# Router, scatters and expert products of a four-layer block: work spread over steps, second expert phase in split fp32r

## The diff under test

- The second router's first half: its logits are computed in parts (three blocks, then one block per period) and copied out by ScalarE; its steps on VectorE lie in later periods, its ranks in period 16, its 16 scatters in periods 16 to 19. All of the second half's logits are computed in attention as well. TensorE no longer waits there for the router's sums.
- In both expert phases the second half's 16 scatters each wait for one more tile to be done.
- TensorE gets products of the identity with itself, written to a bank that isn't read, ahead of some of its waits.
- In expert phase 2 each fp32 operand is split into a high part rounded to fp32r and the rest, and a product is the sum of three: high with high, high with low, low with high. The gate and up weights are split in attention's last periods, the down weights (loaded over the gate weights) in the first two steps, the activations by ScalarE (high) and VectorE (low) in each step. Tiles are loaded four ahead in place of three.

```diff
@@ -599,7 +601,7 @@
                     value_or_gate(it + 1, 3)
                     if it == ROUTED_AT:
                         pe.wait_ge(tl.xl_ready, now(it - 1))
-                        pe_logits(pe, m, xTh, xTl, 0, psY[:, 0])
+                        pe_logits(pe, m, xTh, xTl, 0, psY[:, 0]).then_inc(m.lg_ready, 1)
                     rms_spread(it)
...
                 for piece in (squares_half, rms_transposed_half, rms_spread_half, project_out_half, tail_half):
                     for h in range(2):
+                        if piece is tail_half:
+                            pe_warm(pe, ident, psB[:, 0, 0:P], WARM_TAIL[h])
                         piece(h)
                     if piece is rms_spread_half:
                         pe.wait_ge(tl.xl_ready, now(LAST - 1 + tl.turn0))
                         pe_logits(pe, m, xTh, xTl, 1, psV[:, 1], slice(0, 2))
                     if piece is project_out_half:
                         pe_logits(pe, m, xTh, xTl, 1, psV[:, 1], slice(2, 4))
+                pe_warm(pe, ident, psB[:, 0, 0:P], WARM_TAIL[2])
...
+    def gates_in(self, QS, KS):
+        flat = [a[:].rearrange("p s c -> p (s c)") for a in (QS, KS)]
+        self.gh, self.gl = [a[:, 0:KD * GCOLS].rearrange("p (k c) -> p k c", k=KD) for a in flat]
+        self.xh, self.xl = [a[:, KD * GCOLS:KD * GCOLS + 2 * D].rearrange("p (r c) -> p r c", r=2) for a in flat]
+        self.down_raw = self.gu[0:FK, :, 0:DCOLS]
+
+    def gate_piece(self, j):
+        k, part = divmod(j, GPIECES // KD)
+        n = GCOLS * KD // GPIECES
+        return k, slice(part * n, (part + 1) * n)
+
+    def gate_high(self, act, j):
+        k, cols = self.gate_piece(j)
+        act.activation(self.gh[:, k, cols], self.gu[:, k, cols], ACT.Copy).then_inc(self.gh_done, 1)
+
+    def gate_low(self, dve, j):
+        k, cols = self.gate_piece(j)
+        dve.wait_ge(self.gh_done, j + 1)
+        dve.tensor_tensor(self.gl[:, k, cols], self.gu[:, k, cols], self.gh[:, k, cols].bitcast(F32), ALU.subtract)\
+           .then_inc(self.gl_done, 1)
+
+    def down_load(self, sp, k):
+        sp.wait_ge(self.gl_done, (k + 1) * GPIECES // KD)
+        sp.dma_start(self.down_raw[:, k], self.wd_in_dram[k * FK:(k + 1) * FK, 0:DCOLS]).then_inc(self.raw_in, 16)
...
-RANKS_AT = 3
+RANKS_AT, FIRST_SENT = 2, 2
+WARM_TAIL, WARM_HEAD = (3, 4, 12), (4, 8)
+GCOLS, DCOLS, GPIECES = NE * 2 * FH, (NE - 1) * 2 * FH + D, 8
...
+def pe_warm(pe, ident, out, n):
+
+    for _ in range(n):
+        pe.matmul(out, ident[:], ident[:], start=True, stop=True, skip_group_check=True)
...
-    if part.stop == NTH:
-        mm.then_inc(m.lg_ready, 1)
+    return mm
...
+        if self.turn == 0:
+            dve.wait_ge(m.lg_ready, self.h + 1)
...
+    split = last
+    ranks_at = RANKS_AT + split
...
+        if split:
+            wdh, wdl = sb("wdh", [FK, 2, DCOLS], F32R), sb("wdl", [FK, 2, DCOLS], F32R)
+            hTh, hTl = sb("hTh", [FK, 2, 2 * P], F32R), sb("hTl", [FK, 2, 2 * P], F32R)
+        else:
+            wd = sb("wd", [FK, 2, DCOLS])
+            xt = sb("xt", [P, 2, D])
+            hT = sb("hT", [FK, 2, 2 * P])
...
+                LOAD_AHEAD = 4 if split else 3
+                for s in range(-LOAD_AHEAD, STEPS):
+                    if 0 <= s + LOAD_AHEAD < G:
+                        load(s + LOAD_AHEAD)
...
-                for h in range(1 - FIRST_HALF_HERE, 2):
-                    for i in range(TH):
-                        for c in range(2):
-                            pool_scatter(pool, m, xn, turn, h, i, c)
+                for i in range(TH):
+                    for c in range(2):
+                        pool.wait_ge(hid_done, tiles(FIRST_SENT + 2 * i + c) + 1)
+                        pool_scatter(pool, m, xn, turn, 1, i, c)
...
                     pe.wait_ge(xt_done, g)
+                    if split:
+                        pe.wait_ge(xlow_done, j)
...
+                    for w in (m.gh, m.gl):
+                        for k in range(KD):
+                            pe.matmul(psG[:, g % 2, 0:2 * FH], m.xh[:, g % 2, k * P:(k + 1) * P], w[:, k, bass.ds(e, 2 * FH)],
+                                      start=k == 0 and w is m.gh, stop=False)
+                    pe.wait_ge(xlow_done, j + 1)
                     for k in range(KD):
-                        mm = pe.matmul(psG[:, g % 2, 0:2 * FH], xt[:, g % 2, k * P:(k + 1) * P], m.gu[:, k, bass.ds(e, 2 * FH)],
-                                       start=k == 0, stop=k == KD - 1)
+                        mm = pe.matmul(psG[:, g % 2, 0:2 * FH], m.xl[:, g % 2, k * P:(k + 1) * P], m.gh[:, k, bass.ds(e, 2 * FH)],
+                                       start=False, stop=k == KD - 1)
                     mm.then_inc(gu_done, 1)
...
+                    if split:
+                        if j >= 2:
+                            pe.wait_ge(hlow_done, j - 1)
...
                     pe.wait_ge(hT_done, g + 1)
+                    if g >= 2:
+                        pe.wait_ge(y_done, g - 1)
+                    if split:
+                        if j < 2:
+                            pe.wait_ge(m.dl_done, KD)
+                        for w in (wdh, wdl):
+                            for k in range(2):
+                                pe.matmul(psY[:, g % 2, 0:D], hTh[:, g % 2, k * P:(k + 1) * P], w[:, k, bass.ds(e, D)],
+                                          start=k == 0 and w is wdh, stop=False)
+                        pe.wait_ge(hlow_done, j + 1)
+                        for k in range(2):
+                            mm = pe.matmul(psY[:, g % 2, 0:D], hTl[:, g % 2, k * P:(k + 1) * P], wdh[:, k, bass.ds(e, D)],
+                                           start=False, stop=k == 1)
+                        mm.then_inc(dn_done, 1)
+                        return
...
-                pe_logits(pe, m, xTh, xTl, 1, psL, EARLY_LOGITS)
+                if not last:
+                    pe_logits(pe, m, xTh, xTl, 1, bank[1][:, 1], slice(TPC, NTH)).then_inc(m.lg_ready, 1)
+                pe_warm(pe, ident, psX[:, 0:P], WARM_HEAD[turn])
                 x_transposed(0)
                 for s in range(STEPS):
                     if s < G:
                         gate_up(s)
-                    if s == RANKS_AT:
+                    if s == ranks_at:
                         pe_ranks(pe, m, turn, 1, psZ[:, P:2 * P])
+                    if split and s + 1 < G:
+                        x_transposed(s + 1)
                     if 0 <= s - 1 < G:
                         hid_transposed(s - 1)
-                    if s + 1 < G:
+                    if not split and s + 1 < G:
                         x_transposed(s + 1)
                     if 0 <= s - 2 < G:
                         down(s - 2)
...
+                def hidden_high(j):
+                    g = tiles(j)
+                    act.wait_ge(th_done, g + 1)
+                    act.wait_ge(dn_done, g - 1)
+                    act.activation(hTh[:, g % 2], psH[0:FK, g % 2, 0:2 * P], ACT.Copy).then_inc(hT_done, 1)
...
-                act_ratio(act, m, turn, 0)
+                if not last:
+                    act_ratio(act, m, turn, 0)
                 x_out(0)
                 for s in range(STEPS):
                     if s < G:
                         silu(s)
+                    if split and s < KD:
+                        act.wait_ge(m.raw_in, 16 * KD)
+                        act.activation(wdh[:, s], m.down_raw[:, s], ACT.Copy).then_inc(m.dh_done, 1)
                     if s + 1 < G:
                         x_out(s + 1)
+                    if split and 0 <= s - 1 < G:
+                        hidden_high(s - 1)
                     if 0 <= s - 2 < G:
                         y_copy(s - 2)
...
+                def x_low(j):
+                    g = tiles(j)
+                    dve.wait_ge(xt_done, g + 1)
+                    dve.wait_ge(gu_done, g - 1)
+                    dve.tensor_tensor(m.xl[:, g % 2], psX[:, 0:D], m.xh[:, g % 2].bitcast(F32), ALU.subtract).then_inc(xlow_done, 1)
+
+                def down_low(k):
+                    dve.wait_ge(m.dh_done, k + 1)
+                    dve.tensor_tensor(wdl[:, k], m.down_raw[:, k], wdh[:, k].bitcast(F32), ALU.subtract).then_inc(m.dl_done, 1)
+
+                    if split:
+                        dve.wait_ge(hT_done, g + 1)
+                        dve.wait_ge(dn_done, g - 1)
+                        dve.tensor_tensor(hTl[:, g % 2], psH[0:FK, g % 2, 0:2 * P], hTh[:, g % 2].bitcast(F32), ALU.subtract)\
+                           .then_inc(hlow_done, 1)
+                        return
...
-                first.shares()
-                second.take(psL)
+                if last:
+                    second.n = TAKEN
+                else:
+                    first.shares()
+                    second.take(bank[1][:, 1])
+                if split:
+                    x_low(0)
                 for s in range(STEPS):
                     if s < G:
                         hidden(s)
```

(166 more changed lines are left out.)

16 lines of the change are left out of this document (6 added, 10 removed).

## The computation

```python
def _L0_ffn_ref(x, gate_up_proj, down_proj, router_w):   # 8 experts, H = 176, top 2
    logits = h @ router_w.T
    probs = jax.nn.softmax(logits.astype(jnp.float32), axis=-1)
    vals, idx = lax.top_k(probs, TOP_K)
    vals = vals / vals.sum(axis=-1, keepdims=True)
    combine = combine.at[jnp.arange(T)[:, None], idx].add(vals)
    def step(acc, per_expert):
        gup, dp, cw = per_expert
        gate, up = jnp.split(h @ gup.T, 2, axis=-1)
        y = jax.nn.silu(gate) * up @ dp.T
        return (acc + cw[:, None].astype(acc.dtype) * y, None)
...
x = x + _L0_attn_a_ref(_layernorm(x, axis=-1), ...)
x = x + _L0_ffn_ref(_layernorm(x, axis=-1), ...)
x = x + _L0_attn_b_ref(_layernorm(x, axis=-1), ...)   # 16 heads of 16, window 128, 16 persistent keys
x = x + _L0_ffn_ref(_layernorm(x, axis=-1), ...)
```

## Where the time went without the edit

| | us |
|---|---|
| time before, median of 3 (range) | 904.51 (901.53 to 910.78) |
| profiled execution, its own time / its span | 902.99 / 900.9 |
| TensorE busy (share of the span) | 704.5 (78%) |
| VectorE / ScalarE / GpSimd busy | 500.7 / 288.8 / 292.9 |
| mean granted TensorE clock | 0.847 of full speed |
| second router's last 32 logit products, first start to last start | 720.27 to 726.88 |
| expert phase 2, first gate product to last | 728.3 to about 870 |

### Its profile

One profiled execution on the slowest core, in us unless ns is written; L12 is line 12 of the kernel. 1 busy time (PEld: TensorE's weight loads), 2 busy tenths in 40 slices (PEclk: granted clock), 3 DMA queues, 4 the chain that ended last, 5 costly groups with the idle time before them and its releaser, 6 DMA issues. The chain is left out here.

```text
span 900.9 us, 14252 instructions
## 1 busy us (share of the span) xinstructions
PE 704.5 (78%) x4791; PEld 532.3 (59%) x4791; DVE 500.7 (56%) x1086; ACT 288.8 (32%) x570; POOL 292.9 (33%) x356
## 2 busy tenths in 40 slices
PE   1158989898456769898859999998888598699970
PEld 1145767676354547665647887787766366466750
DVE  5738597969952322255476687773874334122433
ACT  1004233333102224343313355551435223243430
POOL 1400111110360393242244444441357504203305
PEclk9998889987566979999755799996899759799995
DMA  9900000000025533336275155541401154334534
GB/s 311 323 0 1 1 0 1 1 1 0 1 81 128 158 106 104 119 118 156 74 106 82 27 73 72 73 62 12 72 27 37 36 122 137 97 100 126 174 111 134
DMA packets 63226, 75.66 MB, mean 84 GB/s; under 512 B 9410, under 2 KB 57930, under 8 KB 62550
## 3 DMA queue, kind: packets, MB, share of 16 engines
q1 hardware_dynamic: 54998, 56.14, 25.2%
q0 software_dynamic: 6144, 16.79, 6.2%
q10 hardware_dynamic: 2016, 1.84, 1.6%
HBM read 33.43 MB, written 28.57 MB: 69 GB/s over the span
## 5 line engine op out<-in xcount | busy, mean ns | idle before, releaser
L1378 PE MATMUL bank<-f_wgu,f_xt 128*128 x368 | 140.2, 507 | 31.4 <-issue 21.6
L1478 DVE TENSOR_TENSOR f_hid<-f_act_g,bank 128x176 f32<-128x176 f32 x92 | 31.0, 337 | 172.4 <-ACT f_act_g L1444 154.9
L1378 PEld LDWEIGHTS bank<-f_wgu,f_xt 128*128 128x128 f32 x368 | 69.8, 203 | 69.9 <-issue 47.3
L1185 POOL DMA_INDIRECT back<-ys,f_slots x64 | 63.1, 986 | 134.0 <-DMA ys<-f_yout 99.6
L1400 PE MATMUL bank<-f_wd,f_hT 88*128 x368 | 97.9, 390 | 2.4 <-DMA f_wd<-in_wd 2.4
L1173 POOL DMA_INDIRECT xs<-xn,f_slots x64 | 64.3, 1005 | 86.6 <-DVE f_slots L1142 69.5
L2229 ACT ACTIVATE b_prob<-bank 128x1024 f32<-128x1024 f32 x60 | 61.5, 1026 | 66.4 <-PE bank L2029 63.4
L1908 POOL TENSOR_SCALAR_AFFINE_SELECT b_prob<-b_prob 128x512 f32<-128x512 f32 x60 | 38.1, 635 | 108.1 <-ACT b_prob L2229 107.9
L1400 PEld LDWEIGHTS bank<-f_wd,f_hT 88*128 88x128 f32 x368 | 65.5, 198 | 8.7 <-issue 2.6
L2310 DVE COPY_PREDICATED bank<-b_later,bank 128x512 f32<-128x512 int32 x60 | 41.5, 692 | 42.2 <-PE bank L1999 31.1
L1444 ACT ACTIVATE f_act_g<-bank 128x176 f32<-128x176 f32 x92 | 29.3, 318 | 100.9 <-PE bank L1378 86.3
(11 more groups left out here) (352 smaller groups left out, 1580.6 us busy)
## 6 DMA issues: line engine op xcount, KB each, us to landing
f_xin<-xs SPq DMA_DIRECT2D x92, 128.0 KB
ys<-f_yout SPq DMA_DIRECT2D x92, 128.0 KB
xs<-f_zero SPq DMA_DIRECT2D x2, 2944.0 KB, 21.5
f_wd<-in_wd SPq DMA_DIRECT2D x4, 935.0 KB
b_QS<-b_qh SPq DMA_DIRECT2D x28, 128.0 KB
f_wgu<-in_wgu SPq DMA_DIRECT2D x2, 1408.0 KB, 8.6
b_KS<-b_kh SPq DMA_DIRECT2D x21, 128.0 KB, 5.2
x_tok<-in_x SPq DMA_DIRECT2D x4, 512.0 KB, 5.8
```

The costliest lines, as they stand in the source:

```text
L1185: pool.indirect_dma_start(back[:, n % GB, e], None, m.ys[h], bass.IndirectOffsetOnAxis(m.slots[:, h, e, i:i + 1], 0)).then_inc(m.got[n % G ...
L1378: mm = pe.matmul(psG[:, g % 2, 0:2 * FH], xt[:, g % 2, k * P:(k + 1) * P], m.gu[:, k, bass.ds(e, 2 * FH)], start=k == 0, stop=k == KD - 1)
```

## Timing with the edit

Faster: a run takes 4.2% less time than it did.

The changed kernel takes 865.12 us (861.05 to 868.63, 4 runs) against 903.02 us (897.43 to 910.78): a ratio of 0.9584, 95% interval 0.9531 to 0.9638, or some 38 us less. The profiled execution took 861.05 us, with a span of 859.3 us and a mean granted clock of 0.871.

What follows compares the result with a forecast made beforehand. TensorE was taken to set the pace where the change acts, partly at half clock. Terms 8 + 5 - 3 + 18 - 5 + 4 + 15 = 42 us gave about 862; 858 us was likeliest, several being cautious, range 836 to 882.

Steps and rivals of the forecast that it cites:

- the term that the forecast held to be the largest: Second expert phase: splitting products into fp32r takes a tile from 2.49 to 2.1 us, 18 us over 46 tiles.
- The scatter burst starves the other engines; spreading recovers 15 us over both phases: Both expert phases: one scatter per tile recovers most of the time lost at the bursts of 16, 15 us.
- one idle piece of 8.45 us put down to "issue": Second expert phase: TensorE stands 8.45 us during the scatter burst; with the slow clock about 10 us go there.
- Attention's router runs at half clock; spreading it gives 8 us: Attention: 20 us at mean clock 0.62 return to 1.00 with logits spread and no router wait, about 8 us.
- The second half's logits leave the path and give 5 us, identity products and gate weights' splitting cost 3: Logits of 720.3 to 727.1 us fill attention's gaps, gaining 5 us; gate splitting and identity products cost perhaps 3.
- A tile falls from 2.49 to 2.1 us, 18 us over 46 tiles, less 5 for the down weights, plus 4 at the start: Second expert phase: fp32r gains 18 us, down weights' splitting costs about 5, less half-clock time at the start returns 4.
- The way to a slower kernel that the forecast named: Split phase: gate-to-gate round at 3.2 us a tile loses 33 us, ending near 913 us; slower by over 1%: 0.03.
- the split's 17: Expert phase 2: the fp32r split gives 17 us net, from 18 - 5 + 4.

## Review

### Why the prediction was right, and where its steps were off

The kernel went from 903.02 to 865.12 us, where 858 us was forecast, in a range of 836 to 882. The main cause is the spreading of the scatters. With only the wait that holds each scatter back taken out of the changed kernel, it took 890.24 us, and each expert phase was 13 us longer (154.1 for 141.2 us, 142.5 for 129.5). With only that wait put into the kernel before, it took 887.09 us against 907.29 us, and the phases were 10.1 and 9.7 us shorter. Most of the rest, about 11 us, is the router's first half no longer in attention's middle: put back, the kernel took 878.83 us. The split fp32r products, the term that the forecast held to be the largest, net nothing that can be measured: with plain fp32 products the kernel took 867.34 us.

- **The scatter burst starves the other engines; spreading recovers 15 us over both phases.** The mechanism was right, the size too small: 18 us alone on the old kernel, about 26 us in the changed one (a ratio of 0.9868 to the kernel before in place of 0.9584). The forecast had counted one idle piece of 8.45 us put down to "issue", and some slow clock. In the run with the burst ScalarE stood 7.5 and 5.9 us for a releaser named only "remote", and VectorE 13.7 us and TensorE 12.0 us behind it. With half-clock products on either side, a burst costs more than its longest gap. ScalarE's second wait was for the silu of a tile whose gate products had ended 13 us earlier, so it wasn't data from TensorE. The Trainium skill, "Runtime: NRT & Kernel Launch", section "Instruction fetch mechanics", says that each sequencer fetches its instructions in 16 KiB blocks over a DMA queue of its own. That the scatters delayed such a fetch is a guess that the trace doesn't bear out: no transfer of an instruction queue is recorded from 742 to 770 us in that run. What holds the engines stays open; that the burst does is shown twice.

- **Attention's router runs at half clock; spreading it gives 8 us.** Right mechanism, size too small. The stage fell from 262.8 to 244.4 us, and 16.0 of these 18.4 us lie in one piece of its middle, from the 36th to the 41st of its exponentials, which took 36.9 us before and 20.9 after. The 8 us came from one stretch of 20 us at a clock of 0.62; but the clock was at 0.50 from 615 us on already, in the stretch before it, and TensorE waited there and behind it as well. Which part did it was not in the forecast. With the 32 logit products in one row, and no wait for the router, attention took 254.7 us and that piece 33.4 us. In both kernels TensorE's clock falls to 0.50 of full speed near there after a short idle time; in the changed kernel it is at 0.88 within 4 us of the stretch where it fell, with the row of thin products it stays at 0.50 for some 23 us, though TensorE counts as busy all the time. The Trainium skill, "TensorE: Matmul & The Clock Gate", Part 1, says that there are just the two clocks, 1.2 and 2.4 GHz, and that activity releases the lower one; the rows at 0.50 and 1.00 agree, and those in between are stretches that hold a change. But how long the clock stays down differs without the row too: with plain fp32 products in phase 2 and the logits spread it was 0.50 for 16 us at this place, and attention took 248.6 us. So of the 18 us the row accounts for 6 to 12, and single executions say no more. What the waits for the router's sums add is not resolved: with row and waits the ratio to the kernel before is 0.9702, with the row alone 0.9648, and the intervals overlap.

- **The second half's logits leave the path and give 5 us, identity products and gate weights' splitting cost 3.** This step failed in sign. From attention's last transposed score product to the first gate product of phase 2 it took 26.0 us before and 34.5 after. The split of the gate weights is 4.4 us of that (30.1 us without it); eight pieces each of 0.79 us on ScalarE and 0.88 us on VectorE stand between the steps of a chain of latencies. The identity products are at most 1.4 us (33.1 us without them), and for the kernel as a whole they give nothing that can be measured: without them it took 865.83 us. At attention's start they raise the clock, from 0.56 to 0.58 in three kernels without them to 0.77 and more in five with them over 30 us, and bring the work there forward by 2 to 4 us. Of the 8.5 us some 3 are left. The first half's scatters now lie in these periods, on the engine that also computes the deviations; that they are the cause was not tried.

- **A tile falls from 2.49 to 2.1 us, 18 us over 46 tiles, less 5 for the down weights, plus 4 at the start.** Mis-sized, and the failed step is to take the product count for the period of the tile. Over the last 36 tiles the steady period is 2.34 us: from 742.13 to 827.67 us are 35 periods, with 3.6 us taken out for one stall. Some tiles do run at 2.16 us, others at 2.41, where six gate and up products take 1.22 us of the chain in place of 0.96. That is 0.15 us a tile gained in place of 0.39. The first ten tiles took 43 us, because the split also puts VectorE on the path: the low part of each input must be ready before the last gate products, and on that engine it stands behind two pieces of 2.98 us for the down weights, then four comparisons of 0.7 us of the router. In the kernel before with the scatters spread and fp32 products, the first ten tiles took 33 us. So the split gained much less than 17 us in the phase: 8.6 against the changed kernel with fp32 products (138.1 us), which waits 4.0 us for its down weights at the start, and 2.1 against the kernel before with the scatters spread (131.6 us), which differs in other parts too. What it gained went back in the tail. The way to a slower kernel that the forecast named, a round over silu, copy and low part that takes 3.2 us a tile, did not set the pace of the steady tiles.

That the total came out so near is luck in the sizes: the errors went both ways. By the stages of the two profiled executions, attention gained 10 us more than forecast, expert phase 1 6 us more, and the part ahead of it 5 us, which no term named. The tail lost 10 us more than forecast, and phase 2 gained 13 us less (11.8 in place of 24.5, the split's 17 and half of the scatters' 15). The 5 us ahead of phase 1 are assigned to nothing: without the identity products it took 274.2 us to that point, with them 273.7, and the two executions of the same old code differ by 2.6 us there.

### What to carry to other kernels

A burst of indirect DMAs from GpSimd is priced by what the other engines do meanwhile: spread over the steps of a pipeline that has time for them, they gave 18 to 26 us for one wait. The wait did not part all of them: in the changed kernel the first six of the 16 still went out in a row. Replacing a product by three cheaper ones moves work to the engines that make the parts; before counting TensorE's gain, see what else stands in line on them in the first steps, and what the splitting of the weights holds up. Rows of products with few columns are better placed between wide ones: a row of 32 cost 6 to 12 us here. And compare a stage with more than one execution, where the clock can fall in one and not in the next.

### What the runs showed of the hardware

- With GpSimd issuing 16 indirect DMAs in a row, one every 1.27 us, ScalarE stood idle for up to 7.5 us on instructions whose inputs were ready, 5.9 us before a silu, without a recorded releaser; VectorE and TensorE waited behind it. With six in a row and the others held back (changed kernel, 728 to 790 us) ScalarE's longest wait of this kind was 1.6 us, and no wait put down to issue or remote was over 2.8. ScalarE's longest was 3.3 us with seven in a row (the changed kernel with fp32 products) and 2.6 us with eight (the kernel before with the scatters spread).
- 32 products of 8 and 16 columns took 0.21 us each at a granted clock of 0.50 and the clock stayed there for their 7 us and 9 us beyond. In the run with row and waits the same row took 3.5 us at full clock, and the clock fell to 0.50 within 2 us of its end, though TensorE had been busy without a gap for 8 us.
- At that place of attention the clock stayed at 0.50 for 23 us with the row alone. Without it, it stayed there for 16 us in one execution and for some 3 us in two others, and in one it did not fall.
